# Who mixes a weight quarter, who spreads keys, and the order of x turns and expert products

### Which function is being tuned?

```python
h = einsum('bhid,oi,od->bho', x, weighted_sum, weight)          # x is (4, 512, 256, 4)
# attention: 16 heads of 16, each query sees a window of 13 keys, plus a relative bias
q, k, v = split(layernorm(h) @ qkv_w.T + qkv_b)
attn = softmax(q * HEAD_DIM**-0.5 . k[window] + rpb)
h = h + (attn . v[window]) @ proj_w.T + proj_b
# experts: in each group of 32 tokens, each of 32 x 4 expert slots picks its best token
n = layernorm(h).reshape(4, 16, 32, 256)
logits = einsum('bgtd,des->bgtes', n, controller) + tie
perm = (logits == max over t)
inner = relu(einsum('bgesd,desf->bgesf', einsum('bgtd,bgtes->bgesd', n, perm), f1) + bias)
h = h + einsum('bgesd,bgtes->bgtd', einsum('bgesf,esfd->bgesd', inner, f2), perm)
```

### Which lines change?

The last quarter of `w_mix` is made by ScalarE in eight pieces (one tap each) instead of by GpSimd in two. ScalarE issues two of the four key spreads of batch 0. The weight remainders `qkv_weights(1)` come behind the last tile's norm, and ScalarE's value weights behind the casts of the normed tokens. On TensorE the turn of the first x tile of batch 1 and that of the expert bias come ahead of the first scores. After each expansion round both halves of the second expert product follow, and `interT_b` is placed over `f1_early` and the part of `dispT` that the first two rounds read.

```diff
-        dispT_from = at[0]
+        f1_early_from = at[0]   # ahead of f1_early
-        at[0] = dispT_from
+        at[0] = f1_early_from
         interT_b = place("interT_b", NG, EXPERTS)
...
-                for g in range(4):
+                for g in range(2 if first else 4):
                     sp.dma_start(k_bd[32 * g:32 * g + 32, :, g, PAD:PAD + SEQ], kT[32 * g:32 * g + 32, :, :]).then_inc(k_spread, 16)
...
-            scores(0, WIDE0 + 1, (0, 1, 2))
             pe.wait_ge(f_bias_loaded, 64)
             turn4(0, X0[0] + 5, [f_bias_sb[0:32, :]])
+            turn_x(1, 0, after(PREP, jobs_in(0)[0]))
+            scores(0, WIDE0 + 1, (0, 1, 2))
             for b in range(3):
...
-                turn_x(b + 1, 0, x_jobs)
+                if b > 0:
+                    turn_x(b + 1, 0, x_jobs)
...
             expand(0)
             expand(1)
-            contract(0, 0)
-            expand(2)
-            contract(0, 1)
-            expand(3)
-            contract(0, 2)
-            contract(0, 3)
             for rnd in range(4):
+                contract(0, rnd)
                 contract(1, rnd)
+                if rnd < 2:
+                    expand(rnd + 2)
...
+            act.wait_ge(tok_w_loaded, 32)
+            for o in range(2):
+                for d in range(TAPS):
+                    nc.scalar.mul(w_mix[:, o, 3 * C // 4:C, d], w_sum_sb[:, o, 3 * C // 4:C], w_taps_sb[:, o, d:d + 1]).then_inc(w_mixed_late, 1)
...
-            for n in (1, 0, 2):
+            qkv_high(1)
+            qkv_high(0)
             act.wait_ge(filled[7], 2)
             nc.scalar.copy(flat(w_proj_high[:, :, :]), bank[7][:, :]).then_inc(proj_high_done, 1)
             for i in range(2):
                 high(i, X0[i] + 4, xnT_high[:, i, :])
+            qkv_high(2)
...
             keys(0, 1, WIDE0, True)
+            for g in (2, 3):
+                nc.scalar.dma_start(k_bd[32 * g:32 * g + 32, :, g, PAD:PAD + SEQ], kT[32 * g:32 * g + 32, :, :]).then_inc(k_spread, 16)
...
+            normalise_first(3, rstd_ready)
             qkv_weights(1)
-            normalise_first(3, rstd_ready)
...
+            take_x(0, after(HIGH0, high_in(0)))
             row_maxima(0, 0, WIDE0 + 1)
...
-            pool.wait_ge(tok_w_loaded, 32)
-            mix_weights(nc.gpsimd.tensor_tensor, 3, w_mixed_late)
```

### Where does the old version spend its time?

How to read it: one execution, slowest core, us unless ns; L and a number is a source line. 1 busy time by engine, 2 the same in 40 slices (tenths; PEclk the granted TensorE clock), 3 DMA queues, 4 the chain that set the end, 5 groups by cost and what they waited for, 6 DMA issues and landing times.

```text
span 259.5 us, 7659 instructions
## 1 busy us (share of the span) xinstructions
PE 242.3 (93%) x3160; PEld 208.1 (80%) x3160; DVE 180.9 (70%) x401; ACT 122.9 (47%) x237; POOL 82.3 (32%) x101
## 2 busy tenths in 40 slices
PE   7899889999999999999999999999888597989995
PEld 6899578998888998888899798878666487976662
DVE  4656725887857687947778779887995344766674
ACT  2543643355442445553435555275777223753331
POOL 4942401123611113540122487382897000000000
PEclk9999999999999999999999999999999999999999
DMA  6933969640049831016800804936999600002222
GB/s 216 336 54 80 313 159 196 180 145 3 0 108 182 200 92 74 4 37 168 124 3 1 301 25 90 194 50 120 189 194 212 260 5 5 3 0 79 85 85 81
DMA packets 35895, 30.17 MB, mean 116 GB/s; under 512 B 21286, under 2 KB 31766, under 8 KB 35862
## 3 DMA queue, kind: packets, MB, share of 16 engines
q1 hardware_dynamic: 33718, 29.41, 46.0%
q10 hardware_dynamic: 2144, 0.29, 0.7%
HBM read 23.28 MB, written 4.35 MB: 106 GB/s over the span
## 4 chain that ended last, share of the span: by engine, by line
PE 78%; DVE 9%; issue 3%; ACT 3%; DMA 3%; POOL 2%; SPq 1%; ACTq 0%; DVEq 0%; POOLq 0%
PE bank L385 21%; PE bank L375 19%; PE bank L711 6%; PE bank L484 5%; PE bank L466 4%; PE bank L743 4%; PE bank L550 3%; PE bank L692 3%; PE bank L642 3%; PE bank L643 2%; PE bank L498 2%; DMA k_bd<-kT 1%; PE bank L519 1%; DMA w_taps_sb<-L_tok_weight 1%; PE bank L524 1%
## 5 line engine op out<-in xcount | busy, mean ns | idle before, releaser
L1380 POOL TENSOR_TENSOR score<-score,row_max 128x512 f32<-128x512 f32 x16 | 16.8, 1051 | 68.8 <-DVE row_max L1058 68.8
L1004 DVE TENSOR_TENSOR xT_low<-bank,xT_high 128x512 fp32r<-128x512 f32 x32 | 20.6, 686 | 15.7 <-ACT xT_high L791 15.6
L791 ACT CAST xT_high<-bank 128x512 fp32r<-128x512 f32 x32 | 17.4, 595 | 16.1 <-PE bank L375 16.1
L812 ACT COPY h<-bank 128x256 f32<-128x256 f32 x16 | 6.0, 373 | 25.2 <-DVE stat L1014 25.2
L375 PE MATMUL bank<-ident,x_sb 128*128 128x128 f32 x128 | 17.1, 276 | 0.5 <-ACT f_biasT L787 0.4
L948 ACT COPY dispT<-bank 128x512 f32<-128x512 f32 x30 | 15.6, 604 | 3.9 <-PE bank L643 3.8
L787 ACT COPY mixed<-bank 128x512 f32<-128x512 f32 x16 | 9.4, 586 | 15.4 <-PE bank L375 15.4
L1330 DVE COPY mixed<-bank 128x512 f32<-128x512 f32 x16 | 11.1, 692 | 7.9 <-PE bank L375 7.8
L466 PE MATMUL bank<-k_bd,q_eo 128*32 128x128 f32 x512 | 15.8, 274 | 0.7 <-DMA k_bd<-kT 0.7
L375 PE MATMUL bank<-ident,interT_a 128*128 128x128 f32 x64 | 15.6, 285 | 0.9 <-DVE interT_b L763 0.9
L375 PEld LDWEIGHTS bank<-ident,x_sb 128*128 128x128 f32 x128 | 14.1, 141 | 2.1 <-issue 1.7
(11 more groups left out here) (172 smaller groups left out, 634.6 us busy)
## 6 DMA issues: line engine op xcount, KB each, us to landing
x_sb<-x SPq DMA_DIRECT2D x16, 512.0 KB, 5.4
f_sb<-L_ffn_f SPq DMA_DIRECT2D x16, 256.0 KB, 10.2
v_bd<-v_scratch SPq DMA_DIRECT2D x16, 136.0 KB, 4.2
k_bd<-kT SPq DMA_DIRECT2D x16, 128.0 KB, 2.8
v_scratch<-v_sb SPq DMA_DIRECT2D x8, 256.0 KB, 2.2
f_early<-L_ffn_f SPq DMA_DIRECT2D x4, 512.0 KB, 5.5
f_late<-L_ffn_f SPq DMA_DIRECT2D x4, 512.0 KB, 11.6
out<-y_sb SPq DMA_DIRECT2D x16, 128.0 KB, 1.7
```

Source lines behind the costliest of these rows:

```text
L791: nc.scalar.copy(dst, bank[i][:, :]).then_inc(high_done[i] if done is None else done, 1)
L1004: nc.vector.tensor_tensor(dst, bank[i][:, :], high_part.bitcast(F32), ALU.subtract).then_inc(copied[i], 1)
L1380: nc.gpsimd.tensor_tensor(rows, rows, row_max[:, t, :].unsqueeze(2).broadcast_to([P, 16, KEYS]), ALU.subtract).then_inc(shifted, 1)
```

### How long did it take before?

| | |
|---|---|
| time, median of 3 runs (range) | 262.63 us (262.34 to 262.88) |
| profiled execution | 261.29 us, of which span 259.5 us |
| granted TensorE clock | 1.0 |
| TensorE matmul busy | 242.3 us (93%) |
| VectorE busy | 180.9 us (70%) |
| ScalarE busy | 122.9 us (47%) |
| GpSimd busy | 82.3 us (32%) |
| chain that ended last | PE 78%, DVE 9%, issue 3%, ACT 3%, DMA 3%, POOL 2%, SPq 1% |

### Did it help?

Faster: a run takes 1.2% less time than it did.

The changed kernel took 258.21 us (median of 4, 257.98 to 258.59). The kernel before took 262.49 us (median of 4, 260.81 to 262.88). The ratio of the two is 0.9882, with a 95% interval of 0.985 to 0.9914: 3.1 us less, from 2.3 to 3.9. Put on the 262.63 us above, that is 259.5 us; the bare median of 258.21 us lies under the low end of the forecast range.

| start of ... (us) | before | after | gained in between |
|---|---|---|---|
| first token product | 9.85 | 9.48 | 0.37 |
| key matmuls, second half | 29.93 | 29.17 | 0.39 |
| first token product of batch 1 | 44.68 | 42.81 | 1.11 |
| first expansion | 203.04 | 201.15 | 0.02 |
| turns of the result | 230.87 | 227.56 | 1.42 |

A forecast was written before the change was run, and what follows sets the result against it. TensorE was taken to bound the kernel, busy 242.3 of 259.5 us, with gains only where it waits: 0.7 + 0.7 + 0.1 + 0.9 = 2.4 us off 262.63, so 260.3 us, range 259.3 to 261.8.

The forecast's parts named there:

- the expert products: Short expert products: two contractions ahead of each later expansion remove most of TensorE's 1.4 us issue idle, 0.9 us; earlier 1.8 us stays.
- Before the scores: Before the first scores: two queues issue the last key spread 1.3 us earlier, x turn fills the rest; returns 0.7 us.
- The start: Kernel start: without GpSimd's mixing VectorE's pieces get faster, first weight turns about 0.6 us earlier, all behind moves 0.7 us.
- The order of the norm: Last norm ahead of the weight remainders: 0.1 us at most, since VectorE's later work does not shrink.
- the later gains: Gains after the start, put at 1.6 us in the forecast's strongest other side, which came to 263.4 us.
- the feared loss: Start: ScalarE's eight strided pieces cost 0.6 us each, not 0.2, first casts 2.4 us later, 263.4 us; chance of slower 0.04.

### Why was the prediction right in direction and too small?

The forecast was 2.4 us less, 260.3 us (259.3 to 261.8); the ratio says 3.1 us less (2.3 to 3.9), and the profiles 3.3 us. The idea that the gain lies where TensorE waits, and that the rest of the kernel passes it on, held: between batch 1's first token product and the first expansion the lead changed by 0.02 us. The largest part of the gain is a shorter stretch of expert products, where TensorE waits for its own instructions: 27.83 us before, 26.41 us after. All four terms of the sum were off, three of them too small and one too large, so that the total came near is partly luck. The terms:

- **Main cause, the expert products: mechanism right, size too small (0.9 us forecast, 1.42 in the profile).** The forecast read TensorE's idle time on "issue" as instructions that arrive too slowly, and expected two slow contractions between the short expansions to remove most of the later pauses. TensorE's instructions do arrive in blocks of 256 (16 KB packets that start 3.4 to 4.2 us apart), while the short matmuls use 373 instructions in 2.84 us. In eight profiles of this case TensorE paused 23 times in this stretch, and each pause ended 1.2 to 1.6 us behind the end of such a packet. The old order paused 1.83, 0.19, 0.13 and 1.20 us, 3.35 in all; the new one pauses 1.83 and 0.72 us, 2.55 in all. That is 0.8 us of the 1.42. The other 0.6 is in the runs of matmuls between the pauses (contractions 15.5 to 15.1 us busy, late expansions 4.5 to 4.2), which the forecast left out. It goes with the number of pauses: outside them the stretch took 24.48 us with four, 24.4 in three profiles of the old order with three, and in the new order 23.86 with two and 24.22 with three; why is not shown. The order alone made the kernel 1.0 us faster (0.2 to 1.8) and the stretch 0.87 us shorter.
- **What that term lacked is the position.** 54 one-element transposes ahead of the expansions, which shift the stream by 108 instructions and do no work, made the changed kernel 2.6 us slower by the ratios, with 5.39 us of pauses. With the same shift the old order took 29.76 us and the new one 29.61 us for the stretch. So the gain depends on where the block boundaries fall, and since the forecast did not count instructions, that they fell well was luck.
- **Before the scores: forecast 0.7, profile 1.11 us, and half of its reason was wrong.** TensorE waited here for keys that four DMAs spread. The forecast took sharing the key spread over two queues as what brings the keys in time. The x turn and the bias turn alone, with all four spreads on one queue, took 13.68 us from key matmuls to the products of batch 1, against 13.64 us with both. The two turns fill 1.6 us, more than the wait. That wait is no constant either: in five profiles with the scores first it was 0.4, 0.7, 0.7, 1.5 and 1.5 us, since the last spread landed 3.3 to 4.4 us after its issue. The forecast took the one value of 0.72. It also set ScalarE's queries 1.3 us later, to end near 37.1 us, for which the rows it names have no line; they ended at 36.13 us against 35.85 before, ahead of the scores at 38.16.
- **The start: forecast 0.7, profile 0.37 us.** The forecast expected that TensorE starts as much earlier as VectorE's mixing lets it. ScalarE's eight pieces took 2.09 us instead of the 1.6 assumed, and VectorE sped up as forecast (2.94 to 2.10 us). Missed was that TensorE's own weight turns bind next. They take 0.23 us each until its clock is full and about 0.11 us after. With the mixing moved, the first token product came at 9.09, 9.48 and 9.88 us as full clock came at 5.57, 6.72 and 7.55 us, a mean of 9.48 against 9.90 in five profiles with the old mixing. In the earliest of the three ScalarE's pieces bound the start in their turn. The mixing alone measured 0.9976 (0.9945 to 1.0007) of the time before, so its gain is not clear of nothing.
- **The order of the norm: forecast 0.1 at most, profile 0.39 us.** The step that missed was the costing of VectorE's chain as if it had no slack. It had waited 0.38 us for ScalarE's cast of the normed tokens; with the norm ahead of the weight remainders and ScalarE's value weights behind that cast, the wait is gone. Alone, this part measured 1.0003 (0.9987 to 1.0019) of the time before, so its gain is seen in the trace and not in the time.

Alone, the four parts gave 1.0, 0.7, 0.6 and -0.1 us, 2.2 in sum against 3.1 for the whole; with intervals of about 0.4 to 0.9 us to either side on each, the difference says nothing. The forecast's own terms take 262.63 us to 260.2, and the later gains that it set against the feared loss add up to 1.7 us and not 1.6; neither changes an answer.

The feared loss, ScalarE's strided pieces at 0.6 us each, did not come: they took 0.26 us.

### What carries over to other kernels?

Where the profile puts idle time of TensorE on "issue" in a run of short matmuls, count the instructions between pauses. If they lie 256 apart, spreading the short matmuls among long ones can help, but only a run tells: here it took 0.87 to 1.42 us off the stretch, and nothing once the stream was shifted by 108 instructions. Time the kernel again after any edit that adds instructions earlier, since that shift alone moved this one by 2.6 us. And when two measures hide the same wait, count it once: the turns placed ahead of the scores had the whole of it to win, and sharing the spread won nothing on top.

### What was not expected of the hardware?

- In the profile of the old order with the shifted stream, TensorE's granted clock fell to 0.50 within a pause of 3.38 us for instructions and stayed there for 3.4 us, and 124 matmuls took 3.18 instead of 1.98 us. A pause of 3.19 us in the shifted new order had no such fall.
- The time at which TensorE's record reaches full clock at the start ranged from 4.44 to 7.55 us over eight profiles. In the three with ScalarE's mixing the first token product starts up to 0.8 us apart with it.
- The first pause in the shifted streams was longer (3.19 and 3.38 us) than in the unshifted ones (1.83 to 2.10). The boundary came about 0.75 us sooner there, yet the packet ended later, 4.0 to 4.1 us behind the start of the first expansion against 3.3 to 3.5 us. The DMA share was 0.94 to 1.02 in the first 2 us from that start in all eight profiles, so this traffic does not tell them apart; what does stays open. So does what sharing the key spread would bring without the x turn; it was not run.
